# Unread products of TensorE in the last stage, and a 2 MB memset of GpSimd moved ahead of the norms' roots, in an eight-core decoder

### What does this kernel compute?

```python
def _L1_xattn_ref(x, latents, ...):            # x = ctx_1024, latents = layernorm(residual)
    xn, ln = layernorm(x, gm, bm), layernorm(latents, gl, bl)
    q = ln @ Wq
    k, v = split(concatenate([xn, ln], axis=-2) @ Wkv)
    q, k, v = heads(q), heads(k), heads(v)     # 8 heads of 64
    attn = softmax((q / scale) @ k.T)
    return (attn @ v) @ Wout
...
def _L1_ffn_ref(x, w_gate, w_up, w_down):      # ternary weights, int8 rows
    gate = silu(_bitlinear(x, w_gate)); up = _bitlinear(x, w_up)
    return _bitlinear(gate * up, w_down)
x = x + _L1_xattn_ref(ctx_1024, _layernorm(x), ...)
x = x + _L1_ffn_ref(_layernorm(x), ...)
```

### What was edited?

The roots of both norms go behind the memset of `qt` in GpSimd's stream, and the last stage's TensorE stream gets 20 products after the last turn-in and 8 after the first `turn`. They multiply the bf16 identity with 256 columns of the down weights into a PSUM bank that `down(0)` overwrites later; nothing reads them.

```diff
     def gpsimd(pool):
-        lnx.reciprocal_root(pool)
-        lnl.reciprocal_root(pool)
         pool.wait_ge(wlo_done, len(SPLITS))
         pool.wait_ge(xt_done, NB)
         pool.memset(qt[:], 0.0).then_inc(zeros_set, 1)
+        lnx.reciprocal_root(pool)
+        lnl.reciprocal_root(pool)
         ahead.gpsimd(pool)
         following.gpsimd(pool)
...
     def tensor(pe):
         wd = w_q[:, 2, :].rearrange("p (c f) -> p c f", c=KI)
 
+        def unread(n):
+            pe.wait_ge(k.res_done["e"], NB)
+            for _ in range(n):
+                pe.matmul(po[0][:], ident_b[:], wd[:, 0, :], start=True, stop=True)
+
...
         turn_in(pe, 3)
         turn(0)
+        unread(8)
         up(pe, 3, 0)
```

More of the change, by code:

```diff
@@ L2703, in tensor @@
         up(pe, 2, 1)
+        unread(20)
         turn_in(pe, 3)
         turn(0)
+        unread(8)
         up(pe, 3, 0)
```

### What did one profiled run look like?

The page is one execution under the profiler, slowest core; times in us unless marked ns, Lnnn a source line. Parts: engine busy times, 40 slices in busy tenths (PEclk is TensorE's granted clock), DMA queues, the critical chain, the costliest instruction groups (busy, mean ns, idle before and its releaser), DMA issues.

```text
span 411.2 us, 6734 instructions; the slowest of 8 cores (409.2 to 411.2 us)
## 1 busy us (share of the span) xinstructions
PE 371.3 (90%) x2409; PEld 318.3 (77%) x2409; DVE 262.8 (64%) x641; ACT 196.0 (48%) x401; POOL 73.2 (18%) x106
## 2 busy tenths in 40 slices
PE   1989999998999999999995799997997999999663
PEld 1867877798799999999985677787985779998332
DVE  4665866564852333444458566799778968587883
ACT  3561376755322333445564176435346535446562
POOL 5471212110340000000036620103014000000000
PEclk9999999975999999999999599999998999999968
DMA  8993891003625844100343710001035000000001
GB/s 165 243 295 110 259 307 51 2 2 100 231 78 114 284 155 155 51 27 26 129 141 108 219 71 2 0 2 53 2 98 210 0 0 2 2 1 2 0 1 51
DMA packets 15316, 38.51 MB, mean 94 GB/s; under 512 B 3882, under 2 KB 10548, under 8 KB 13108
## 3 DMA queue, kind: packets, MB, share of 16 engines
q1 hardware_dynamic: 14516, 35.99, 28.8%
q0 software_dynamic: 768, 2.10, 1.6%
HBM read 32.58 MB, written 5.51 MB: 93 GB/s over the span
## 4 chain that ended last, share of the span: by engine, by line
PE 53%; DVE 13%; issue 3%; POOL 3%; DMA 2%; ACT 2%; DVEq 0%; ACTq 0%; POOLq 0%
PE ab_ring L1452 7%; PE c_yb L1469 6%; PE c_p L1452 6%; PE d_pj L114 3%; PE e_po L2305 3%; PE d_pj L115 3%; PE e_sc L2276 3%; PE d_pj L116 3%; POOL cy_yg L1062 2%; PE e_pj L114 2%; PE e_pj L115 2%; PE e_pj L116 2%; DMA cy_yg<-moe_outs,cz_slot_row 1%; PE e_pj L2325 1%; PE d_pkv L1863 1%
## 5 line engine op out<-in xcount | busy, mean ns | idle before, releaser
L1062 POOL DMA_INDIRECT cy_yg<-moe_outs,cz_slot_row x8 | 9.9, 1235 | 93.9 <-DMA moe_outs<-ca_xn 92.0
L422 ACT ACTIVATE ab_late_pr<-ab_ring,ab_mx 128x128 f32<-128x128 f32 x64 | 18.3, 378 | 3.0 <-DVE ab_mx L502 3.0
L624 PEld LDWEIGHTS ab_po<-ab_v,ab_wt 128*128 128x128 f32 x128 | 16.0, 191 | 3.1 <-issue 2.9
L502 DVE TENSOR_REDUCE ab_mx<-ab_ring 128x4 f32<-128x512 f32 x16 | 11.0, 690 | 10.9 <-PE ab_ring L639 9.9
L2276 PE MATMUL e_sc<-ee_kt,eq_qt 128*128 128x256 f32 x64 | 16.9, 389 | 0.7 <-DVE el_pr L2181 0.6
L114 PE MATMUL d_pj<-w_attn_hi,d_x_hi 128*128 128x512 f32 x32 | 14.8, 461 | 2.5 <-DVE d_x_lo L1694 2.2
L639 PE MATMUL ab_ring<-ab_km,ab_late_qt 128*128 128x512 f32 x32 | 16.9, 611 | 0.0
L2159 ACT ACTIVATE el_pr<-el_pr 128x512 f32<-128x512 f32 x16 | 10.1, 632 | 13.7 <-DVE el_pr L2181 13.7
L2305 PE MATMUL e_po<-ee_v,el_pt 128*128 128x65 f32 x128 | 16.0, 269 | 0.0
L660 PEld LDWEIGHTS ab_po<-ab_v,ab_wt 128*128 128x128 f32 x128 | 15.9, 198 | 0.0
L660 PE MATMUL ab_po<-ab_v,ab_wt 128*128 128x17 f32 x128 | 15.8, 259 | 0.0
(11 more groups left out here) (454 smaller groups left out, 1121.5 us busy)
## 6 DMA issues: line engine op xcount, KB each, us to landing
cr_resident<-in_moe_w SPq DMA_DIRECT2D x8, 1536.0 KB, 11.3
ca_raw<-in_moe_w SPq DMA_DIRECT2D x2, 1536.0 KB, 16.7
cl_next_raw<-in_attn_w SPq DMA_DIRECT2D x2, 1024.0 KB, 6.0
moe_rows<-ca_xn SPq DMA_DIRECT2D x1, 1920.0 KB, 20.8
cx_xrow<-moe_rows SPq DMA_DIRECT2D x11, 128.0 KB, 3.1
moe_outs<-cu_yrow SPq DMA_DIRECT2D x8, 128.0 KB, 2.0
cn_next_raw<-in_attn_w SPq DMA_DIRECT2D x1, 1024.0 KB, 5.8
cm_next_raw<-in_attn_w SPq DMA_DIRECT2D x1, 1024.0 KB, 5.9
```

Of the source, the lines that this page charges most:

```text
L422: last = act.activation(pr[:, u % 4, j, :], units[u % 2][:, j, :], ACT.Exp, bias=mx[:, u % 4, j:j + 1])
L624: last = pe.matmul(po_heads[b % 2][:, h, 0:H0E + 1], wt[:, b % 2, 4 * i + n, :], v1[:, b, h, :], start=True, stop=True)
L1062: pool.indirect_dma_start(yg[:, n, :], None, ahead.outs, bass.IndirectOffsetOnAxis(ap=slot_row[:, n:n + 1], axis=0)).then_inc(gathered[b], 16)
```

### How fast was the old version?

| | |
|---|---|
| median of 3 runs | 414.86 us (414.45 to 417.88) |
| the profiled execution's own time, beside its span | 413.09 us, span 411.2 us (core 7; cores 409.2 to 411.2) |
| busy: PE, DVE, ACT, POOL | 371.3 (90%), 262.8 (64%), 196.0 (48%), 73.2 (18%) us |
| chain that ended last | PE 53%, DVE 13%, POOL 3%, issue 3%, DMA 2%, ACT 2% |
| granted TensorE clock, 309.8 to 313.4 / 313.4 to 316.6 / 316.6 to 318.4 us | 0.96 / 0.51 / 1.00 |
| granted TensorE clock, 388 to 391 / 391 to 394 / 397 to 400 / 400 to 403 us | 1.00 / 0.60 / 0.76 / 1.00 |
| two tiles of `el_xn` at L171 ahead of the memset, from 308.90 us | 0.73 us |
| last transposes of the context rows (L2025) | end at 296.5 us |
| VectorE from 296.89 to 302.7 us | only TENSOR_TENSOR: L1754 x2 1.29 us, L2043 x1 0.69 us twice, L1762 |
| the same kinds beside the GpSimd memset of L2061 (283.44 to 287.0 us) | L2082, 512 wide, 0.68 us; L1754 x2 1.28 us |
| TensorE without work from 278.2 to 280.0 us | clock 1.00 before, in and behind it |
| eight products of 256 bf16 columns (L2696) at full clock, from 403.99 us | 1.03 us, the next begins after 0.87 us |

### Did it help?

Run time went down by 0.58%.

The changed kernel takes 412.21 us (median of 11 runs, 411.7 to 414.63), the kernel before 414.86 us (11 runs on the same chip): 2.65 us less. The ratio is 0.9942, 95% interval 0.9918 to 0.9965: clear of noise, within 1%.

The account below looks back on a forecast made before the run. The prediction took the chain that ends last as the bound, changed at the latent attention's start and in the feed-forward block: 414.86 - 2.4 - 0.95 = 411.5 us, range 409.3 to 413.6.

Parts of the forecast that it names:

- The memset at its new place holds nothing: Latent attention's start: memset ahead of the roots, about 296.6 to 300.1 us, beside VectorE's tensor_tensor work only, holding nothing new.
- The rival: Latent attention's start: the moved memset holds VectorE's splits by 3.1 us at 297 us; slower by over 1% had 0.04.
- The move gains 2.4 us: Latent attention's start: ScalarE, tied up until 313.5 us, limits the gain; the low part starts near 315.25, not 317.68 us.
- TensorE's remaining wait of about 1.7 us: Latent attention: TensorE waits some 1.7 us ahead of the low part; 1.8 us elsewhere left the clock at 1.00.
- The 20 products fill TensorE's wait of 3.01 us: Feed-forward block: 20 products of about 0.11 us, 2.2 us together, fill the wait, ending 0.9 us before the transposes are due.
- the forecast's way to a slower kernel: Splits held 3.1 us; products at half clock, 4.3 us, push transposes 1.2 us: about 416.8 us; over 1% slower 0.04.
- The clock gives back 0.95 us: Feed-forward block: last batch's up projections at full clock end 1.7 us sooner; only VectorE's 0.95 us SiLU wait goes.
- the sum of 2.4 + 0.95 = 3.35 us: Whole kernel: the gains at the latent attention's start, 2.4 us, and in the feed-forward block, 0.95 us, add up.
- the first part: Latent attention's start: moving the memset ahead of the roots gains 2.4 of the 3.1 us.
- the second term: Feed-forward block: the unread products keep the clock up for the last batch's up projections, a gain of 0.95 us.

### Why the time came out inside the range, and what in the forecast was wrong

The 2.65 us come from one cause: **GpSimd's 3.5 us memset no longer runs beside VectorE's last two norm applications.** Before, these took 3.88 to 4.07 us in place of 0.73, TensorE stood for 2.7 to 2.9 us, and its clock was then at 0.50 for 3 to 7 us on every core. With the memset moved alone, the stretch from the context's turn-in to the first scores takes 37.03 us on the median core in place of 41.16. With the memset left where it was and only the form of those two applications changed, it takes 37.38 us and the kernel 0.9922 of its time (0.9873 to 0.9972). With the unread products alone the kernel takes 0.9984 of it (0.995 to 1.0018), no gain clear of noise, and its last stage takes 0.71 us more on the mean of the cores.

Point by point:

- *The memset at its new place holds nothing.* Right. It ran from 297.6 to 301.1 us on the slowest core, and VectorE's tensor_tensors beside it kept their 1.29 and 0.69 us. The rival, by which it would hold them for 3.1 us, fell.
- *The move gains 2.4 us, as ScalarE and the split of the rows limit it.* The mechanism was right and the term was sized too small, by one core in one execution. Core 7, whose rows were read, did gain 2.37 us (40.40 to 38.03); the mean of the eight is 3.65. On core 7 the gate weights reached ScalarE late (it was idle for 1.58 us on their DMA before, 1.02 us with the change), so it was tied up when the memset let go. That is not a trait of core 7: with the memset moved alone, ScalarE did not wait for these weights there, and the same stretch took 37.03 us. On cores 1, 5 and 6 ScalarE waited for no weights in either kernel, and the gains were 4.1, 5.0 and 4.1 us. On core 4 the wait was 0.24 us before, ScalarE then stood 2.21 us for TensorE, and the low clock lasted from 311 to 318 us, twice as long as on core 7: there the gain was 4.68 us.
- *TensorE's remaining wait of about 1.7 us leaves the clock alone.* Right on all eight cores of the changed kernel: waits of 0.90 to 1.41 us at a clock of 1.00. The margin is thin. With the memset moved alone one core waited 1.87 us, its clock fell to 0.50 behind the wait, and the stretch took 39.55 us there, while a wait of 1.8 us in an earlier stage of the kernel before left the clock at 1.00.
- *The 20 products fill TensorE's wait of 3.01 us and end 0.9 us before the transposes of the rounded batch 0 are due.* Wrong, and this is the step that failed. It was a misreading of the diff: the products stand ahead of the last turn-in, the transposes that bring the last batch's rows in. They ran at full clock, 2.35 us for the 20, and not at half clock as the forecast's way to a slower kernel had it. They hold the turn-in by 2.18 us, 0.7 us of which hide behind a SiLU of ScalarE, and the rounding of batch 0 comes 1.50 us later on every core (5.02 us from the first row scale to the second, 3.52 before). Put behind the turn-in, the same 20 products leave it at 3.52 us, and the wait is in fact filled, with 0.83 us left over (3.01 less the forecast's 2.2 is 0.8, not 0.9).
- *The clock gives back 0.95 us.* The size was about right: from the third row scale to the fourth it takes 3.18 us in place of 4.24, 3.06 at best. But the 1.50 us of the held turn-in outweigh it, and the clock, which before fell once in this stage, between 391 and 398 us on core 7, can also fall at its end; the part from the last row scale to the last sum then takes 9.0 to 10.0 us in place of 7.94. That happened on none of 8 cores before, on 2 of 8 in the changed kernel, on as many with the memset moved alone and no product added, on 3 of 8 with the products alone, and on 7 of 8 with the 20 products moved behind the turn-in, where the last stage took 19.26 us against 19.24 before. So on the changed kernel's mean core the products made the last stage 0.63 us longer than with the memset moved alone (20.08 against 19.45). With 22 more products in the later stretch in which TensorE has little work the late fall was gone on all 8 cores.

So the sum of 2.4 + 0.95 = 3.35 us stood on two wrong sizes that went opposite ways: on the mean core the first part is 3.65 us and the second a loss of 0.84. The forecast time, 411.5 us, is 0.7 us low. That the measured one lies in the range is the memset's doing and, for the second term, luck: a term of the wrong sign was covered by the other's being too small.

The Trainium skill, page "SBUF — State Buffer", section "Who interferes with whom", says that VectorE and GpSimd contend only over the port pair they share, and that "it's an exclusive lock". By it tensor_scalar can run in a mode that uses the pair, and an instruction with two SBUF inputs contends with a GpSimd instruction that reads SBUF, not with one that only writes it. The runs agree with both: the pair of tensor_scalars of 0.73 us took 3.88 to 4.07 us beside a memset, which only writes, and the pair in the two-input form took 0.88. The lock itself is not seen in the traces.

### What carries over to other kernels?

When a short VectorE instruction shows several times the length of its twin, look at GpSimd's row at that moment: moving the memset to a stretch where VectorE runs other forms, or giving the held instruction another form, took 3.6 to 3.7 us off the stage of the mean core here, whichever of the two was done. Work that only keeps TensorE's clock up is itself in TensorE's queue: it belongs behind the last instruction for which another engine waits, not ahead of it (1.50 us here), and the clock has to be followed to the end of the kernel, as a fall that is averted early can come late instead. Such work saved 1.18 us of the last stage only once it filled every thin stretch, and no run shows yet what that saves of the whole time. Size a term on several cores, as the core that the page shows may be one with little to win in that execution (2.4 against 3.65 us), and read from the source which instruction an added line stands ahead of.

### What did the runs show of the hardware that was not expected?

- Whether a VectorE instruction is held by a GpSimd memset depended on its form and on where it reads: the same arithmetic on the same data took 3.88 to 4.07 us as a pair of tensor_scalars and 0.88 us as a pair of scalar_tensor_tensors, and a pair of tensor_scalars that read PSUM kept its 1.28 us. Of the held pair it was the first instruction that took long, 3.57 to 3.76 us; the second, behind the memset's end, took 0.40.
- The granted clock fell without a long wait. With the 20 products behind the turn-in the longest waits of TensorE on core 1 from 392 us on were 1.32 and 1.58 us, in stretches where it was busy for 0.68 and 0.69 of 2 us, and within the second wait the clock went to 0.50. A single wait of 1.34 us between full stretches, in the attention stage, left it at 1.00.
- The same work did not always bring the same clock. With the products alone six cores had the same waits of TensorE in the last stage, 0.88, 1.32 and 1.58 us; on one the clock then fell and the part from the last row scale took 9.02 us, on five it stayed at 1.00 and it took 7.94. What decided between them no run shows, so a count of cores, and not one core, tells what a change does to the clock.
